# One decoder block in fp32: the maximum and score matmuls of self- and cross-attention read 64 rows per head, where they read 96 or 97 rows per pair of heads

**Profile.** How to read it: one execution, slowest core, us unless ns; L and a number is a source line. 1 busy time by engine, 2 the same in 40 slices (tenths; PEclk the granted TensorE clock), 3 DMA queues, 4 the chain that set the end, 5 groups by cost and what they waited for, 6 DMA issues and landing times.

```text
span 296.0 us, 6608 instructions; the slowest of 8 cores (288.2 to 296.0 us)
## 1 busy us (share of the span) xinstructions
PE 256.8 (87%) x1895; PEld 195.2 (66%) x1895; DVE 173.6 (59%) x331; ACT 162.4 (55%) x310; POOL 95.1 (32%) x117
## 2 busy tenths in 40 slices
PE   0269549899999999899999989899989699999995
PEld 0257449676666767455677545377646499999994
DVE  4772126886787796187976437387991235841111
ACT  6472203597786666754768744176996535413221
POOL 5545600031231025800012990000561034942332
PEclk9997958899999999999999968699999979999999
DMA  6999980400020111810000710623224000001001
GB/s 170 273 300 236 224 189 2 92 20 19 21 64 1 44 67 48 149 69 18 3 4 18 139 35 0 220 89 91 75 79 146 2 0 2 1 2 47 2 1 44
DMA packets 13326, 22.26 MB, mean 75 GB/s; under 512 B 4148, under 2 KB 7724, under 8 KB 13292
## 3 DMA queue, kind: packets, MB, share of 16 engines
q1 hardware_dynamic: 12156, 19.61, 24.8%
q0 software_dynamic: 1136, 2.23, 3.7%
HBM read 12.08 MB, written 1.74 MB: 47 GB/s over the span
## 4 chain that ended last, share of the span: by engine, by line
PE 74%; DMA 12%; issue 5%; DVE 4%; ACT 3%; SPq 1%; POOL 0%; ACTq 0%; DVEq 0%; POOLq 0%
PE ps L325 19%; PE ps L551 16%; PE ps L581 14%; PE ps L563 13%; DMA ks<-sq_v 7%; PE ps L742 6%; DMA craw<-ctx_t 2%; DMA qs<-rows 2%; PE ps L594 2%; DVE nm L1001 1%; PE ps L500 1%; PE ps L610 1%; PE ps L522 1%; PE ps L602 1%; ACT pr L817 1%
## 5 line engine op out<-in xcount | busy, mean ns | idle before, releaser
L1001 DVE TENSOR_REDUCE nm<-ps 128x1 f32<-128x512 f32 x160 | 103.1, 684 | 40.8 <-PE ps L551 39.6
L817 ACT ACTIVATE pr<-ps 128x512 f32<-128x512 f32 x160 | 89.4, 597 | 46.6 <-PE ps L563 43.5
L551 PE MATMUL ps<-ks,qs 96*128 96x512 f32 x160 | 72.4, 471 | 10.6 <-DMA ks<-sq_v 7.0
L563 PEld LDWEIGHTS ps<-qs,ks 97*128 97x128 f32 x320 | 59.7, 198 | 18.6 <-issue 12.2
L563 PE MATMUL ps<-qs,ks 97*128 97x256 f32 x320 | 67.6, 298 | 4.4 <-DMA qs<-rows 3.0
L551 PEld LDWEIGHTS ps<-ks,qs 96*128 96x128 f32 x160 | 31.3, 203 | 30.7 <-issue 29.6
L581 PE MATMUL ps<-pr,v 128*17 128x256 f32 x640 | 48.7, 398 | 0.3 <-ACT pr L817 0.3
L325 PE MATMUL ps<-h,wah 128*128 128x256 f32 x200 | 38.2, 286 | 0.0
L325 PEld LDWEIGHTS ps<-h,wah 128*128 128x128 f32 x200 | 31.2, 193 | 0.9 <-issue 0.8
L919 ACT ACTIVATE gate<-ps,small_sb 128x256 f32<-128x256 f32 x20 | 9.4, 474 | 30.0 <-PE ps L325 30.0
L1268 POOL TENSOR_TENSOR u<-u 128x256 fp32r<-128x256 f32 x20 | 17.9, 904 | 24.8 <-ACT u L927 24.8
(11 more groups left out here) (128 smaller groups left out, 340.5 us busy)
## 6 DMA issues: line engine op xcount, KB each, us to landing
war<-wa SPq DMA_DIRECT2D x6, 640.0 KB, 4.6
wbr<-wb SPq DMA_DIRECT2D x2, 800.0 KB, 4.8
outs<-onraw SPq DMA_DIRECT2D x8, 128.0 KB, 2.5
qs<-sq POOLq DMA_DIRECT2D x16, 64.0 KB, 3.6
wqk1r<-wqk SPq DMA_DIRECT2D x3, 320.0 KB, 9.7
qs<-sq SPq DMA_DIRECT2D x14, 64.0 KB, 2.7
ks<-sq_v SPq DMA_DIRECT2D x3, 256.0 KB, 7.6
ks<-sq_pr SPq DMA_DIRECT2D x3, 256.0 KB, 6.4
```

The costliest lines, as they stand in the source:

```text
L551: nc.tensor.matmul(ps[:, turn_bank("smax", i, qt), :], qs[0:STACK, h, toks], keys_of(p)[0][0:STACK, h // 2, :], start=True, stop=True).the ...
L563: ins = nc.tensor.matmul(ps[:, scores_bank(i, pair), (kt % 2) * HALF:(kt % 2) * HALF + HALF], keys_of(p)[0][0:ROWS, h // 2, kt * P:kt * P ...
L817: nc.scalar.activation(pr_pairs[pair][:, i % ring, :, :].rearrange("p k n -> p (k n)"), ps[:, scores_bank(i, pair), :], ACT.Exp, scale=SCA ...
L1001: nc.vector.tensor_reduce(nm[:, G % 2, qt, j:j + 1], ps[:, turn_bank("smax", i, qt), :], AX_X, ALU.max, negate=True).then_inc(smax_used, 1)
```

**Timings so far.**

| what | value |
|---|---|
| device time, median of 3 runs | 297.32 us (295.13 to 299.3) |
| the profiled execution's own time | 297.66 us |
| its span, slowest core (6); all cores | 296.0 us; 288.2 to 296.0 us |
| PE busy | 256.8 us (87%) |
| PE weight loads busy | 195.2 us (66%) |
| DVE busy | 173.6 us (59%) |
| ACT busy | 162.4 us (55%) |
| POOL busy | 95.1 us (32%) |
| chain that ended last, by engine | PE 74%, DMA 12%, issue 5%, DVE 4%, ACT 3% |
| mean granted TensorE clock by core | 0.942 to 0.971 |

**Task.**

```python
def _attn(x, ctx, wq, wk, wv, wo, bo, heads):
    ...
    sim = jnp.einsum('bhid,bhjd->bhij', q, k) * scale
    a = jax.nn.softmax(sim, axis=-1)
    out = jnp.einsum('bhij,bhjd->bhid', a, v)
    out = out.transpose(0, 2, 1, 3).reshape(b, n, heads * dh)
    return out @ wo + bo
h1 = _ln(x, n1_g, n1_b)
x = _attn(h1, h1, q1, k1, v1, o1_w, o1_b, heads) + x
h2 = _ln(x, n2_g, n2_b)
x = _attn(h2, context, q2, k2, v2, o2_w, o2_b, heads) + x
h3 = _ln(x, n3_g, n3_b)
proj = h3 @ ff_w1 + ff_b1
a, g = jnp.split(proj, 2, axis=-1)
ff = a * jax.nn.gelu(g, approximate=False) @ ff_w2 + ff_b2
return ff + x
```

**Modification.** Each head now has 64 contraction rows of its own: rows 0 to 63 for the even head of a pair, 64 to 127 for the odd one. Within them row 4d + t holds term t (high x high, low x high, high x low) of dimension d, and every fourth row is the fourth term: ones in the keys, zeros in the queries, but for the last one (row 63 or 127), where the negated maximum is placed. The queries of two heads share one slice of `qs`, which shrinks from 20 to 10 slices. The maximum matmul reads 63 rows (96 before), the score matmul 64 (97 before). The copies into the layout now go one term at a time over every fourth partition: three per query tile, six before, and three per key tile as before. The rows of ones come from filling the whole of `ks1` (POOL) and `ks2` (ACT) with ones ahead of the copies, where two transfers placed them; all of `qs` is zeroed by DVE, where ACT, POOL and DVE zeroed a part each. The first normalized tokens, `xn_start`, get a place of their own. The maxima of a group are kept even heads first. The declarations of the semaphores are left out below.

```diff
@@ -43,7 +43,8 @@
 RINGS = (GH + 2, GH + 4)
-STACK = 6 * DH
+TERMS = 4
+STACK = TERMS * DH - 1
@@ -154,10 +155,9 @@
     split = [("wqk1", [P, DC, 5 * P]), ("wo1", [P, DC, D]), ("wq2", [P, DC, 3 * P])]
-    early_lo, early_raw, (_, xn_start), ff_lo, ff_raw = place(
+    early_lo, early_raw, ff_lo, ff_raw = place(
         kept + [(n + k, s, F32R) for n, s in split for k in "hl"],
         [(n + "_", s, d) for n, s, d in kept] + [(n + k, s, d) for n, s in split for k, d in (("h_", F32R), ("r", F32))],
-        [("ks1_first", [P, H // 2 - 3, N], F32), ("xn_start", [P, NT, DC * P], F32)],
@@ -186,10 +186,10 @@
 
-    (wbl, wbh, gate, u), (wbr,), (qs,) = place(
+    (wbl, wbh, gate, u), (wbr,), (_, qs) = place(
         [("wbl", [P, MC, D], F32R), ("wbh", [P, MC, D], F32R), ("gate", [P, 2, HALF], F32), ("u", [P, 4, HALF], F32)],
         [("wbr", [P, MC, D], F32)],
-        [("qs", [P, H, N], F32R)],
+        [("wb_first", [P, MC, D], F32), ("qs", [P, H // 2, N], F32R)],
@@ -204,6 +204,7 @@
     xn = sb("xn", [P, HT, DC * P])
+    xn_start = sb("xn_start", [P, NT, DC * P])
@@ -272,6 +272,10 @@
 
+    def rows_of(h, n):
+
+        return slice(R64 * (h % 2), R64 * (h % 2) + n)
+
@@ -301,22 +305,14 @@
         first = R64 if t == "qkC" and side else 0
-        pairs = heads // 2
-        per = DH * pairs
-        cols = tile_cols(t)
+        pairs = slice(h0 // 2, (h0 + heads) // 2)
+        to = (ks2 if t[:2] == "k2" else ks1) if side else qs
         for part in parts:
             queue.wait_ge(*((sq_lo, n + 1) if part else (sq_hi, n + 1)))
-            for block in [k for k, p in enumerate(K_PARTS if side else Q_PARTS) if p == part]:
-                src = sq_of(t, part).bitcast(F32)
-                if side:
-                    ks = ks2 if t[:2] == "k2" else ks1
-                    queue.dma_start(ks[2 * DH * block:2 * DH * (block + 1), h0 // 2:h0 // 2 + pairs, :].bitcast(F32),
-                                    src[first:first + 2 * per, :]).then_inc(stacked[t][1], 16)
-                    continue
-                for r in range(2):
-                    at = DH * (2 * block + r)
-                    queue.dma_start(qs[at:at + DH, h0 + r:h0 + heads:2, cols].bitcast(F32),
-                                    src[first + r * per:first + r * per + per, :]).then_inc(stacked[t][0 if not part else 2], 16)
+            for term in [k for k, p in enumerate(K_PARTS if side else Q_PARTS) if p == part]:
+                queue.dma_start(to[term:P:TERMS, pairs, tile_cols(t)].bitcast(F32),
+                                sq_of(t, part).bitcast(F32)[first:first + DH * heads, :]).then_inc(
+                                    stacked[t][1 if side else 2 if part else 0], 16)
@@ -541,14 +537,15 @@
                 q, k = tiles_for(p, h)
-                pe.wait_ge(stacked[q][0], 16 * 4)
-                pe.wait_ge(stacked[q][2], 16 * 2)
+                pe.wait_ge(stacked[q][0], 16 * 2)
+                pe.wait_ge(stacked[q][2], 16)
                 pe.wait_ge(stacked[k][1], 16 * 3)
             free = turn_wait("smax", i, qt)
             if free:
                 pe.wait_ge(*free)
             toks = slice((p % 2) * HALF + qt * P, (p % 2) * HALF + qt * P + P)
-            nc.tensor.matmul(ps[:, turn_bank("smax", i, qt), :], qs[0:STACK, h, toks], keys_of(p)[0][0:STACK, h // 2, :],
+            nc.tensor.matmul(ps[:, turn_bank("smax", i, qt), :], qs[rows_of(h, STACK), h // 2, toks],
+                             keys_of(p)[0][rows_of(h, STACK), h // 2, :],
                              start=True, stop=True).then_inc(smax_ready, 1)
@@ -561,7 +558,8 @@
                 ins = nc.tensor.matmul(ps[:, scores_bank(i, pair), (kt % 2) * HALF:(kt % 2) * HALF + HALF],
-                                       keys_of(p)[0][0:ROWS, h // 2, kt * P:kt * P + P], qs[0:ROWS, h, cols_of(p)],
+                                       keys_of(p)[0][rows_of(h, ROWS), h // 2, kt * P:kt * P + P],
+                                       qs[rows_of(h, ROWS), h // 2, cols_of(p)],
                                        start=True, stop=True)
@@ -657,9 +655,6 @@
         pe.wait_ge(v_evac, 2 * NT)
-        for ones in ones_placed:
-            pe.wait_ge(ones, 16)
-
@@ -782,7 +777,7 @@
             for other in before:
-                for side, copies in ((0, 4), (1, 3), (2, 2)):
+                for side, copies in ((0, 2), (1, 3), (2, 1)):
@@ -821,10 +816,6 @@
                 act.wait_ge(max_placed[(G - 1) % 2], 16 * ((G - 1) // 2 + 1))
-            else:
-
-                for placed in ones_placed:
-                    act.wait_ge(placed, 16)
@@ -851,8 +842,8 @@
         act.wait_ge(zeros_ready, 1)
-        nc.scalar.activation(qs[:, 0:8, :], zeros[:, :].unsqueeze(2).broadcast_to([P, 8, N]),
-                             ACT.Copy).then_inc(zero_made["A"], 1)
+        nc.scalar.activation(ks2[:, :, :], zeros[:, :].unsqueeze(2).broadcast_to([P, H // 2, N]), ACT.Identity,
+                             bias=1.0).then_inc(ones_made[1], 1)
@@ -998,7 +989,8 @@
             dve.wait_ge(smax_ready, 2 * i + qt + 1)
-            nc.vector.tensor_reduce(nm[:, G % 2, qt, j:j + 1], ps[:, turn_bank("smax", i, qt), :], AX_X, ALU.max,
+            row = j % 2 * GH // 2 + j // 2
+            nc.vector.tensor_reduce(nm[:, G % 2, qt, row:row + 1], ps[:, turn_bank("smax", i, qt), :], AX_X, ALU.max,
@@ -1040,8 +1032,7 @@
         nc.vector.memset(zeros[:, :], 0.0).then_inc(zeros_ready, 1)
-        nc.vector.memset(rows[0:ROWS - STACK, :].bitcast(F32), 1.0).then_inc(ones_ready, 1)
-        nc.vector.memset(qs[:, 16:H, :].bitcast(F32), 0.0).then_inc(zero_made["C"], 1)
+        nc.vector.memset(qs[:, :, :].bitcast(F32), 0.0).then_inc(zero_made, 1)
@@ -1226,7 +1217,7 @@
                                 pattern=[[-1, P]], channel_multiplier=1).then_inc(ident_ready, 1)
-        nc.gpsimd.memset(qs[:, 8:16, :].bitcast(F32), 0.0).then_inc(zero_made["B"], 1)
+        nc.gpsimd.memset(ks1[:, :, :].bitcast(F32), 1.0).then_inc(ones_made[0], 1)
@@ -1234,6 +1225,7 @@
         weight_lo(1)
+        pool.wait_ge(ones_made[0], 1)
@@ -1283,7 +1275,7 @@
             sp.wait_ge(mt_evac, G + 1)
-            sp.dma_start(qs[STACK:ROWS, GH * g:GH * g + GH, cols_of(p)].bitcast(F32),
+            sp.dma_start(qs[STACK:P:R64, GH // 2 * g:GH // 2 * (g + 1), cols_of(p)].bitcast(F32),
@@ -1320,22 +1312,15 @@
         sp.dma_start(bias[:, :], bias_in[:, 0, :]).then_inc(bias_loaded[0], 16)
+        sp.wait_ge(ones_made[1], 1)
         for t in ("k2A", "k2B", "k2C"):
             stack(sp, t, 1)
-        sp.wait_ge(zero_made["A"], 1)
+        sp.wait_ge(zero_made, 1)
         stack(sp, "qA", 0)
-        sp.wait_ge(zero_made["B"], 1)
         stack(sp, "qB", 0)
+        sp.wait_ge(ones_made[0], 1)
         stack(sp, "kB", 1)
-
-        sp.wait_ge(t_ready, DC)
-        sp.wait_ge(ones_ready, 1)
-        ones = rows[0:ROWS - STACK, :].bitcast(F32).unsqueeze(1).broadcast_to([ROWS - STACK, H, HALF])
-        for ks, placed in zip((ks1, ks2), ones_placed):
-            sp.dma_start(ks[STACK:ROWS, :, :].bitcast(F32).rearrange("p h (k n) -> p (h k) n", k=2), ones)\
-              .then_inc(placed, 16)
         place_max(0)
-        sp.wait_ge(zero_made["C"], 1)
```

More of the change, by code:

```diff
@@ L218, in build_program @@
     bias = sb("bias_sb", [P, D])
-    zeros = sb("zeros", [P, 8])
+    zeros = sb("zeros", [P, H // 2])
     ident = sb("ident", [P, P])
@@ L232, in build_program @@
     wb_loaded = [sem(f"wb_loaded{k}") for k in range(2)]
[L233 to L236, removed]
+    zeros_ready, ident_zero, ident_ready = (sem(n) for n in ("zeros_ready", "ident_zero", "ident_ready"))
+    zero_made = sem("zero_made")
+    ones_made = [sem("ones_made1"), sem("ones_made2")]
     consts_made = sem("consts_made")
```

**Outcome.** Change in run time: -3.3%.

The kernel after takes 286.48 us (median of 4 runs, 286.17 to 287.98); the kernel before, run beside it, 297.81 us. The ratio is 0.9665, with a 95% interval of 0.9567 to 0.9763. That is 11.3 us less, where the forecast was 26 us less.

What follows compares the result with a forecast made beforehand. With score matmuls hidden, VectorE's 119.7 us was to bound the slots; at 85% busy that is 141 us, 26 less than 167. The sum was 297.3 - 26 = 271 us, range 257 to 291 us.

Steps and rivals of the forecast that it cites:

- The start: Before the attention slots: almost nothing changes, as copies move the same bytes and the larger fills have idle engines.
- strongest case for a slower kernel: Matmuls do not overlap and strided copies (21 us of the chain) take half as long again: 307 us; slower by over 2% 0.08.
- The overlap: In the slots, maximum matmul of head i+7 and score matmuls of head i can run side by side in opposite row halves.
- The gain in the slots: Attention slots fall from 167 to 141 us, 26 us less.
- something that could give part back: A lower granted clock on a less busy TensorE can give part of the gain back; no size given.
- every score matmul hide under a maximum matmul: In the slots: if all score matmuls, 13% of the chain, are hidden, their 38 us go.
- VectorE, taken at 85% busy: In the slots: VectorE's 119.7 us of work at 85% busy gives 119.7 / 0.85 = 141 us.

**Why the prediction had the direction and not the size.**

The main cause of the measured 11.3 us is not the matmuls: it is the copies ahead of the slots. On the slowest cores the first exponential starts at 45.7 us instead of 55.0, which is 9.3 of the 11.1 us between the spans. The slots gave 1.8 us (174.8 to 173.0), the feed-forward nothing (66.2 us both). With every copy cut in two halves, and all else as after the change, the kernel took 298.4 us, as long as before the change (298.1 us beside it).

**The start: the prediction said that almost nothing changes there, as the copies move the same bytes. Wrong.** The bytes were the same, the time was not. A 256 KB copy landed in 3.3 us instead of 6.4, and a median 2 KB packet took 84 ns instead of 150. The last key copy on the chain took 10.3 us before the change, and TensorE waited 7.0 us for it on the slowest core; after the change its projections run on to the first maximum matmul, which comes 8.9 us earlier (32.3 instead of 41.2 us, medians over the cores). Two runs on the kernel after undo parts of this. With each copy cut in two the first maximum matmul came 4.0 us later. With the split copies writing 16 contiguous rows instead of every fourth, it came another 7.0 us later and the time was 312.3 us. So number and placement of the copies give more than the 8.9 us back. What the two transfers of ones that fell away and the fills moved to other engines add was not run by itself. The copies also act through the clock. While it waits for them TensorE stands still, and behind that wait its clock was lower: with the split copies it spent 16.3 us at half clock between the first maximum matmul and the first exponential, the kernel before 4.4 us, the kernel after none. That delayed the first exponential of the split kernel by 7.5 us more than its first maximum matmul. The prediction's strongest case for a slower kernel, strided copies half as slow again, had the sign wrong too (and its sum comes to 308 us, not 307).

The Trainium skill, in SBUF — State Buffer, section "Door 1: The DMA port swizzle", says that DMA bandwidth depends on how many of the 16 SBUF ports the partitions reach. By its map 16 contiguous rows of the split copies reach four ports and every fourth of 64 rows reaches eight. The trace agrees in direction (162 against 102 ns per packet). By the same map a block of 32 rows, as the key copies wrote before the change, reaches eight, every fourth of 128 rows, as now, reaches all, and every third of 96 rows reaches all too, though not evenly; but in the kernel before with only the rows placed at every third the packets took 148 ns, as before the change. So the spread is not shown to be the whole mechanism; why every third row doesn't help the early copies stays open.

**The overlap: right.** At full clock the maximum matmul and the first score matmul start at the same time, and a step takes 0.34 us where such a step took 0.56 to 0.58 us before. With the maxima read from the other half of the rows, so that both kinds lie in one half, it took 0.59 us and the kernel 309.8 us. The Trainium skill, in TensorE: Matmul & The Clock Gate, Part 3 on row and column tiling, says that matmuls in different row groups run concurrently; the trace agrees.

**The gain in the slots: forecast 26 us, measured 0.6 us on the median core (170.6 to 170.0).** Three things were off.

The first is the clock. The prediction named it as something that could give part back, without a price. On the median core the slots spent 29.0 us at half clock after the change, 6.8 before. The price comes from cores of the same execution: slots of 163.6 us with 13.7 us at half clock on core 2, of 173.0 us with 37.5 on core 0, so (173.0 - 163.6) / (37.5 - 13.7) = 0.39 us for each; a line through all eight cores gives the same. By such lines the slots would take 170.4 us before and 161.3 us after, both at 6.8 us of half clock, estimates; with both kinds in one half, 170.8 us, so what shortened them is the overlap. The change is worth about 9 us in the slots at equal clock, and 22.2 us more at half clock take 8.7 of it back.

What the clock falls with is shown in part. The kernel before, with nothing changed but that both matmuls read 64 of their 96 rows, spent 138.7 us at half clock and took 360.7 us; the values it works on differ too, as a product and the maximum are left out. With 64 rows and no overlap in the new layout it was 52.9 us, with the overlap 29.0. But with the overlap and half of VectorE's reduction taken away it was 6.8 us, though every such matmul still reads 63 or 64 rows. So in the kernel after the few rows alone did not cost the clock; it was lost where they came together with VectorE's full load.

The second is the step itself. The prediction let every score matmul hide under a maximum matmul (38 us) and so made VectorE the bound. By the starts of the maximum matmuls on all eight cores at full clock, only about 55 of the 160 steps hold nothing but one maximum and two score matmuls, and those fell from 0.56 to 0.34 us at the median. A step with eight output matmuls fell only from 1.14 to 1.08 us, and one with the two transposes of the maxima as well rose from 1.37 to 1.50 us. Why it rose is not shown.

The third is VectorE, taken at 85% busy over slots of 141 us. It was busy 113.5 of the 167 us from 58 to 225 us on the slowest core, 68%, and its work is not spread evenly: from 115 to 123 us it was busy 7.47 of 8 us. With the reduction cut to half the columns the kernel took 270.4 us, 16 us less, with slots of 154.5 us and 6.8 us at half clock; the same cut in the kernel before gave 0.9 us, within its uncertainty. Of those 15.5 us in the slots 8.7 are the clock's by the price above, and about 7 are VectorE's own. Even so relieved, the slots stayed 13.5 us above the 141: that rest is not VectorE's, but lies with TensorE's own steps, as far as the runs tell. TensorE's waits for VectorE are also what stands ahead of some falls of the clock. Core 0 of the kernel after, ahead of one such fall and in it:

```profile
198.00:201.50 3.50, 2.15 (x16) 1.32 (x16) 3.44 (x6) 3.23 (x5) 3.50 (x4) 1.00 0.35 130
201.50:208.00 6.50, 6.30 (x40) 3.11 (x38) 5.49 (x5) 4.15 (x8) 1.27 (x1) 0.50 0.20 41
208.00:215.20 7.20, 6.73 (x41) 3.33 (x39) 0.00 (x0) 3.25 (x6) 0.73 (x1) 0.50 0.35 119
```

VectorE is busy 3.44 of 3.5 us, TensorE 2.15 of them, and then the clock is at 0.50 for 13.7 us although TensorE is busy 13.03 of them. Not every such stop did it: on core 2 TensorE was busy 1.58 of 3 us at the same place, and the clock stayed at 1.00. An average over the whole stage hid both the uneven load and the clock.

**What to carry to other kernels.**

Price a change of layout by the copies that build it, for each copy: the same bytes into every fourth row in fewer transfers brought the first maximum matmul of this kernel 9 us forward, cutting these transfers in two took 4 us of it back, and contiguous rows 7 us more. Cutting the contraction rows of a matmul did not shorten it, and is worth something only if another matmul fills the freed rows at that moment; alone, in the one run that did it, it lost 63 us, with 138.7 us of the slots at half clock. Count the steps in which that other matmul is really there: here they were a third. And when two engines stand near each other in a stage, look for the stretches where the second one is already full, as the gain stops there, and a stop can also be followed by a lower clock of the first one.

**What the runs showed of the hardware.**

- In the kernel before with 64 rows read TensorE was busy 81.49 of 81.9 us and stayed at half clock (0.50). With 96 rows, one stretch at half clock ended after 6.8 us.
- At full clock the kernel before took as long for a step with 64 rows as with 96: 0.47 to 0.58 us.
- A us at half clock cost the slots about 0.4 us (0.39 after, 0.42 before, 0.35 with both kinds in one half).
- A change between a maximum matmul over 127 rows and score matmuls over 64 cost about 0.19 us at full clock. It is no price for every such change: where 64-row matmuls took turns with 128-row output matmuls in the kernel before, a step with eight outputs took 1.12 us at the median, and 1.14 with 96 rows.
- The same 2 KB packets between partitions took 84 to 162 ns at the median, by where the rows lie and how the copies are cut.
